# Two-layer graph attention: the second pass gathers rows per tile, and ScalarE copies them to the steps

## What was changed

The second pass gathers each tile once, into a ring of 18 quads of tiles. ScalarE copies the tile of each step from there into a ring of 12 quads of steps, three quads ahead, at the head of its turn; the ring place of each step's tile is a third row of the schedule, worked out on GpSimd in the node stage. GpSimd waits for each quad's landing before the last gather of the next quad and passes it on by a semaphore; a gather into a used slot waits for ScalarE's copies. The buffers for evicted sums shrink from 4 quads to 2. The indices now come from the host's `srcT`, so the transpose, copy and store of `index1` in the front stage are left out.

```diff
-RQ = 16
+RQ, RT = 12, 18
+BQ1 = 2
+FORE = 3
...
-        sp.dma_start(k.d_index1, index1[:, :]).then_inc(out, 16)
...
-                sp.dma_start(k.index1, k.d_index1).then_inc(index_in, 16)
+                sp.dma_start(k.index1[:, 0:sz.tiles], io["srcT"]).then_inc(index_in, 16)
+                sp.wait_ge(slotted, 1)
+                sp.dma_start(k.tile_block[2:3, :], slot_i).then_inc(index_in, 16)
...
             @block.gpsimd
             def _(pl):
-                for c in range(sz.quads):
-                    if c >= RQ:
-                        pl.wait_ge(sums, 2 * (c - RQ + 1))
+                def land(q):
+
+                    u, n = q % RT, min(QS, sz.tiles - q * QS)
+                    before = QS * ((sz.quads + RQ0 - 1 - u) // RQ0) if u < RQ0 else 0
+                    pl.wait_ge(rows_in[u], 16 * (before + QS * (q // RT) + n))
+                    pl.sem_inc(landed, QS)
+
+                far = (QS + sz.nb) // QS
+                for q in range(sz.tile_quads):
+                    if q >= RT:
+                        pl.wait_ge(expanded, min(q - RT + 1 + far, sz.quads))
                     apart(pl, k.passed)
-                    for t in range(QS):
+                    for t in range(min(QS, sz.tiles - q * QS)):
+                        if t == QS - 1 and q:
+                            land(q - 1)
                         nc.gpsimd.indirect_dma_start(
-                            rows[:, c % RQ * QS + t, :], None, k.d_table1,
-                            bass.IndirectOffsetOnAxis(ap=index1[:, c * QS + t:c * QS + t + 1], axis=0))\
-                            .then_inc(rows_in[c % RQ], 16)
+                            tiles[:, q % RT * QS + t, :], None, k.d_table1,
+                            bass.IndirectOffsetOnAxis(ap=index1[:, q * QS + t:q * QS + t + 1], axis=0))\
+                            .then_inc(rows_in[q % RT], 16)
+                if sz.tiles % QS:
+                    land(sz.tile_quads - 2)
+                land(sz.tile_quads - 1)
...
+                def expand(c):
+
+                    if c % 4 == 0:
+                        held["slots"] = load_steps(nc, k, ET.Activation, 2, c * QS, 4)
+                        _, held["last_tiles"] = nc.values_load_multi_w_load_instructions(
+                            k.tile_block[0:1, c * QS + QS - 1:(c + 4) * QS:QS], engines=(ET.Activation,), min_val=0,
+                            max_val=sz.tiles - 1)
+                    if c >= RQ:
+                        act.wait_ge(sums, 2 * (c - RQ + 1))
+                    act.wait_ge(landed, held["last_tiles"][c % 4] + 1)
+                    for t in range(QS):
+                        last = A.copy(rows[:, c % RQ * QS + t, :].unsqueeze(1), tiles[:, bass.ds(held["slots"][c % 4 * QS + t], 1), :])
+                    last.then_inc(expanded, 1)
+
                 def turn(c):
                     w, m = c - LAG, c - LQ
                     if live(c + 3):
                         distance(c + 3)
+                    if live(c + FORE):
+                        expand(c + FORE)
                     if live(w):
                         for h in range(2):
                             act.wait_ge(sums, 2 * w + h + 1)
-                            if h == 0 and w % 4 == 0 and w >= 8:
-                                act.wait_ge(added, w - 4)
-                                act.wait_ge(bound_out[w // 4 % 2], 16 * (w // 8))
+                            if h == 0 and w % BQ1 == 0 and w >= 2 * BQ1:
+                                act.wait_ge(added, w - BQ1)
+                                act.wait_ge(bound_out[w // BQ1 % 2], 16 * (w // (2 * BQ1)))
...
                     pe.wait_ge(oht_built, c + 1)
-                    pe.wait_ge(rows_in[c % RQ], 16 * QS * (c // RQ + 1))
+                    pe.wait_ge(expanded, c + 1)
```

More of the change, by code:

```diff
@@ L109, in __init__ @@
         self.joins = math.ceil((self.etiles + self.nb - 1) / JB) * JB
+        self.tile_quads = math.ceil(n_tiles / QS)
 def program(nc, io, sz):
@@ L138, in sb @@
             return ctx.enter_context(nc.sbuf_tensor(name, shape, dt))
-        self.tile_block = sb("tile_block", [2, S], I32)
+        self.tile_block = sb("tile_block", [3, S], I32)
         self.iden = sb("iden", [P, P])
@@ L174, in __init__ @@
         self.retired = []
-        self.gathered0 = [ctx.enter_context(nc.semaphore(f"gathered0{u}")) for u in range(RQ0)]
-        self.gathered = [ctx.enter_context(nc.semaphore(f"gathered{u}")) for u in range(RQ)]
+        self.gathered = [ctx.enter_context(nc.semaphore(f"gathered{u}")) for u in range(RT)]
         self.meta_in = ctx.enter_context(nc.semaphore("meta_in"))
@@ L186, in __init__ @@
         self.d_table0 = dr("d_table0", (nbp * BN * 2, 3 * D))
-        self.d_index1 = dr("d_index1", (P, S), I32)
         self.d_type2 = dr("d_type2", (S, P), BF16)
@@ L341, in schedule_out @@
         sp.wait_ge(sched, n)
-        sp.dma_start(k.tile_block[:, :], k.d_sched[:, :]).then_inc(late, 16)
+        sp.dma_start(k.tile_block[0:2, :], k.d_sched[:, :]).then_inc(late, 16)
         sp.wait_ge(type_rows, 1)
@@ L455, in edge_rows @@
     both_f = cut([P, C, P])
-    index1 = sb("index1", [P, S], I32)
     srcf = cut([P, C, P])
@@ L467, in edge_rows @@
     p_s = [banks[2 + u][:, :].rearrange("p (a b) -> p a b", b=P) for u in range(2)]
-    p_b = p_c
     vec, edge_major, ent_out, rows_done, ends_in, sched2, out, sched2_out, turned, kept, numbered = (sem(m) for m in (
@@ L556, in on_vector @@
         v(V.tensor_copy(k.part[:, :], no[:, :]))
-        for j, (dst, ps) in enumerate(((k.code, p_c), (index1, p_s), (k.index0, p_b))):
+        for j, (dst, ps) in enumerate(((k.code, p_c), (k.index0, p_s))):
             for u in range(2):
@@ L565, in on_tensor @@
         pe.wait_ge(kept, 1)
-        for src, ps in ((code, p_c), (srcf, p_s), (both_f, p_b)):
+        for src, ps in ((code, p_c), (both_f, p_s)):
             for u in range(2):
-                if src is both_f:
-                    pe.wait_ge(edge_major, u + 1)
                 for c in range(4 * u, min(4 * u + 4, C)):
@@ L593, in on_sync @@
                      allow_slow_non_contiguous=True).then_inc(sched2_out, 16)
-        sp.wait_ge(edge_major, 6)
+        sp.wait_ge(edge_major, 4)
         sp.wait_ge(out, 16 * 4)
         sp.sem_inc(emptied, 1)
-        sp.dma_start(k.d_index1, index1[:, :]).then_inc(out, 16)
     def join_tables(sp):
@@ L607, in joins_loaded @@
     def joins_loaded(sp):
-        sp.wait_ge(out, 16 * 8)
+        sp.wait_ge(out, 16 * 7)
     return dict(sync=on_sync, join_tables=join_tables, joins_loaded=joins_loaded, gpsimd=on_gpsimd, vector=on_vector, tensor=on_tensor,
@@ L914, in on_tensor @@
                 if b == 0:
-                    pe.wait_ge(edge_major, 6)
+                    pe.wait_ge(edge_major, 4)
                     pe.wait_ge(scaled_w, 1)
@@ L992, in load_steps @@
         k.tile_block[which:which + 1, bass.ds(s0, n)], engines=(eng,), min_val=0,
-        max_val=(k.sz.nb if which else k.sz.tiles) - 1, skip_runtime_bounds_check_because="clamped where it is worked out")
+        max_val=(k.sz.tiles, k.sz.nb, RT * QS)[which] - 1, skip_runtime_bounds_check_because="clamped where it is worked out")
     return vals
@@ L1043, in edges0 @@
         feat_in = [sem(f"feat_in{u}") for u in range(6)]
-        rows_in = k.gathered0
+        rows_in = k.gathered
         oht_built, times, points = sem("oht_built"), sem("times"), sem("points")
@@ L1495, in nodes0 @@
         types_out, types_in = sem("types_out"), sem("types_in")
-        index_in = sem("index_in")
+        index_in, place, slotted = sem("index_in"), sem("place"), sem("slotted")
+        tile_f, low = cut([1, sz.steps]), cut([1, sz.steps])
+        slot_i = cut([1, sz.steps], I32)
         x1_out, rows_out = [sem(f"x1_out{u}") for u in range(2)], [sem(f"rows_out{u}") for u in range(2)]
@@ L1531, in _ @@
                 sp.wait_ge(types_in, 16)
-                sp.wait_ge(index_in, 16)
+                sp.wait_ge(index_in, 32)
+            @block.gpsimd
+            def _(pl):
+                G = nc.gpsimd
+                p = Chain(pl, place)
+                ring = RT * QS
+                p(G.tensor_copy(tile_f, k.tile_block[0:1, :]))
+                p(G.tensor_scalar(slot_i, tile_f, 1.0 / ring, None, ALU.mult))
+                p(G.tensor_copy(low, slot_i))
+                p(G.tensor_scalar(low, low, -float(ring), None, ALU.mult))
+                p(G.tensor_tensor(tile_f, tile_f, low, ALU.add))
+                p(G.tensor_scalar(low, tile_f, 0.0, float(ring), ALU.is_lt, ALU.mult))
+                p(G.tensor_tensor(tile_f, tile_f, low, ALU.add))
+                p(G.tensor_scalar(low, tile_f, float(ring), -float(ring), ALU.is_ge, ALU.mult))
+                p(G.tensor_tensor(tile_f, tile_f, low, ALU.add))
+                G.tensor_copy(slot_i, tile_f).then_inc(slotted, 1)
             @block.vector
@@ L1860, in edges1 @@
         cut = Carve(k.pair)
+        tiles = cut([P, RT * QS, W])
```

(30 more changed lines are left out.)

## The program it belongs to

```python
x_src = (node_embeddings @ W_src + b_src).reshape(num_nodes, H, D)
x_dst = (node_embeddings @ W_dst + b_dst).reshape(num_nodes, H, D)
e = edge_emb[edge_type].reshape(-1, H, D)
combined = jax.nn.leaky_relu(x_src[src] + x_dst[dst] + e, negative_slope=0.2)
logits = jnp.einsum('ehd,hd->eh', combined, att)
mx = jax.ops.segment_max(logits, dst, num_segments=num_nodes)
...
ex = jnp.exp(logits - mx[dst])
sums = jax.ops.segment_sum(ex, dst, num_segments=num_nodes)
attn = ex / jnp.maximum(sums[dst], 1e-12)
msg = x_src[src] * attn[..., None]
agg = jax.ops.segment_sum(msg, dst, num_segments=num_nodes)
...
```

## The kernel as it stood

| | before |
|---|---|
| time, median of 3 | 2954.32 us (2951.77 to 2958.38) |
| profiled execution, its time | 2958.19 us |
| its span | 2956.5 us |
| PE busy | 2356.7 us, 80% |
| DVE busy | 2349.5 us, 79% |
| POOL busy | 1805.2 us, 61% |
| ACT busy | 1420.8 us, 48% |

### Its profile

The page is one execution under the profiler, slowest core; times in us unless marked ns, Lnnn a source line. Parts: engine busy times, 40 slices in busy tenths (PEclk is TensorE's granted clock), DMA queues, the critical chain, the costliest instruction groups (busy, mean ns, idle before and its releaser), DMA issues. The chain is left out here.

```text
span 2956.5 us, 49159 instructions
## 1 busy us (share of the span) xinstructions
PE 2356.7 (80%) x12193; PEld 1793.7 (61%) x12193; DVE 2349.5 (79%) x5939; ACT 1420.8 (48%) x4380; POOL 1805.2 (61%) x1904
## 2 busy tenths in 40 slices
PE   4884999999999999998699767777677766777766
PEld 1342777777777777776445456666566666666655
DVE  7654899999999999999678657767777777777768
ACT  2542555555555555555467553434343433343337
POOL 2003777777777777774300077777777777777745
PEclk9877999999999999999799988888888898888879
DMA  6677767677777777774201243333333333333231
GB/s 121 140 224 210 207 204 203 205 204 204 206 203 205 206 204 206 204 205 131 78 17 34 61 100 75 85 85 86 85 83 74 86 85 85 86 81 76 69 66 44
DMA packets 254566, 387.00 MB, mean 131 GB/s; under 512 B 71192, under 2 KB 170050, under 8 KB 250580
## 3 DMA queue, kind: packets, MB, share of 16 engines
q0 software_dynamic: 86432, 239.62, 30.1%
q1 hardware_dynamic: 133142, 130.82, 17.1%
q10 hardware_dynamic: 34718, 13.43, 1.9%
HBM read 342.74 MB, written 40.92 MB: 130 GB/s over the span
## 5 line engine op out<-in xcount | busy, mean ns | idle before, releaser
L1936 POOL DMA_INDIRECT pair<-d_table,pair x884 | 843.9, 955 | 518.4 <-issue 255.4
L1136 POOL DMA_INDIRECT pair<-d_table,index x884 | 841.7, 952 | 279.5 <-issue 256.8
L2097 PE MATMUL e_p_x<-pair,iden 128*128 128x264 f32 x884 | 333.3, 464 | 287.2 <-issue 219.9
L2054 ACT COPY pair<-e_p_r 122x264 f32<-122x264 f32 x442 | 165.1, 374 | 624.1 <-PE e_p_r L2123 619.2
L1367 PE MATMUL e_p_x<-big,e_oht 128*128 x1768 | 455.1, 380 | 0.0
L1367 PEld LDWEIGHTS e_p_x<-big,e_oht 128*128 128x128 f32 x1768 | 337.5, 191 | 45.7
L1962 DVE SCALAR_TENSOR_TENSOR e_prod<-e_p_x,e_att 128x512 f32<-128x512 f32 x221 | 152.8, 691 | 248.2 <-PE e_p_x L2099 223.9
L2097 PEld LDWEIGHTS e_p_x<-pair,iden 128*128 128x128 f32 x884 | 156.4, 221 | 317.8 <-issue 273.7
L2099 PEld LDWEIGHTS e_p_x<-big,e_oht 128*128 128x128 f32 x1768 | 321.9, 226 | 43.6
L2099 PE MATMUL e_p_x<-big,e_oht 128*128 x1768 | 321.4, 312 | 0.0
L1313 ACT COPY e_bound<-e_p_r 122x272 f32<-122x272 f32 x442 | 164.4, 384 | 324.5 <-PE e_p_r L1391 290.1
(11 more groups left out here) (391 smaller groups left out, 4146.3 us busy)
## 6 DMA issues: line engine op xcount, KB each, us to landing
e_node<-d_node SPq DMA_DIRECT2D x28, 960.0 KB
e_node<-d_node SPq DMA_DIRECT2D x111, 240.0 KB
d_table<-pair SPq DMA_DIRECT2D x54, 360.0 KB, 4.4
pair<-d_table,index POOLq DMA_INDIRECT x884
pair<-d_table,pair POOLq DMA_INDIRECT x884, 2.5
e_feat<-in_edge_attr ACTq DMA_DIRECT2D x442, 16.0 KB
e_feat<-in_edge_attr SPq DMA_DIRECT2D x442, 16.0 KB
e_gate<-d_gate SPq DMA_DIRECT2D x56, 64.5 KB
```

Of the source, the lines that this page charges most:

```text
L1136: nc.gpsimd.indirect_dma_start(rows[:, c % RQ0 * QS + t, 0:3 * D], None, k.d_table0, bass.IndirectOffsetOnAxis(ap=k.index0[:, c * QS + t:c ...
L1936: nc.gpsimd.indirect_dma_start(rows[:, c % RQ * QS + t, :], None, k.d_table1, bass.IndirectOffsetOnAxis(ap=index1[:, c * QS + t:c * QS + t ...
L2097: M(x[:, 2 * h:2 * h + 2, 0:W], k.iden[:, :], rows[:, r + 2 * h:r + 2 * h + 2, :], start=True, stop=False)
```

## Forecast, written ahead of the run

The prediction took GpSimd's gathers to bound the second pass: 2954 - 67 (fewer gathers) + 27 (late landings) + 5 (longer drain) - 2 (front stage) = 2917 us, range 2888 to 2950.

## Timing with the edit

New time over old: 1.015, so slower.

The changed kernel takes 3001.2 us (median of 4 runs, 2996.7 to 3003.8) against 2956.4 us: a ratio of 1.015, 95% interval 1.0128 to 1.0173. It is slower by 45 us. Its profiled execution has a span of 3002.1 us, to be read beside the 2956.5 us of the execution profiled before.

A forecast was written before the change was run, and what follows sets the result against it.

The forecast's parts named there:

- GpSimd bounds the second pass: Second pass: GpSimd's gathers, one per 1.259 us and 5.04 us per quad, set the pace; no other engine is full.
- 53 gathers fewer save 67 us: Second pass, GpSimd: 831 tiles against 884 steps remove 53 gathers of 1.259 us each, -67 us.
- ScalarE's copies cost at most 1.5 us per quad: Second pass, ScalarE: four more copies per quad on 2.03 us busy, together under 3.6 us, so GpSimd stays the path.
- The rival named in the prediction: Second pass: ScalarE's copies await landings, delay evictions and one-hots, and set quads at 5.2 us or more; 2998 us; slower 0.11.
- a late landing holds GpSimd about 1 us: Second pass, GpSimd's new wait: near a node-row load a landing takes 6 us against the wait's 5.0, holding it about 1 us.
- 27 loads of node rows give 27 us: Second pass, GpSimd's new wait: 27 loads of node rows at 1 us each, +27 us.
- The longest landing in the trace of before, 9.6 us: Second pass, gathers: cited as the longest landing, 9.6 us, beside the usual 2.5 us, which was said to cost nothing.
- the transposes left out in front give 2 us: Front stage: leaving out the transposes and the table, -2 us.
- the longer drain costs 5 us: End of the second pass: a longer drain from three quads of look-ahead, +5 us.

## Looking back

### Why the prediction was wrong

The forecast was 2917 us and faster; the kernel takes 3001.2 us and is slower by 1.5%.

The main cause: GpSimd, which sets the pace of the second pass, now waits there itself for a gather's landing, 5 us after that gather started, and when node rows are loaded just before it the landing takes longer than that, some 8.3 us in the stall that was read in detail. In the changed kernel this adds 95 us to the time between first and last gather, more than the 65 us that 53 fewer gathers save. With the wait put one quad later, 10 us after the gather's start instead of 5, and nothing else changed, the kernel took 2899.4 us, and its 831 gathers kept the old pace of 1.26 us. With only the wait added to the kernel before, that kernel took 2994.8 us, 41 us more.

Point by point:

- That GpSimd bounds the second pass, and that 53 gathers fewer save 67 us, was right. With the wait put one quad later, which removed the stalls, the gathers took 1046.7 us instead of 1112.1, 65 us less.
- That ScalarE's copies cost at most 1.5 us per quad and stay off the path was right. They took 0.91 us per quad (201 us in all); cut to 4 of 132 columns they left the time at 2996.7 us. The rival named in the prediction, that ScalarE's turn with the copies at its head becomes slower than GpSimd and sets the pace, was not what happened.
- That a late landing holds GpSimd about 1 us, and 27 loads of node rows give 27 us, is the step that failed. The mechanism was right; the term came to 95 us. It was too small for two reasons.
  - At the old distance between load and gather it was already short. The delay was read off one event of the kernel before: TensorE's quad came 3.5 us late, so the landing was put at 2.5 + 3.5 = 6 us, 1 us past a wait made 5.0 us on. There the quad's last gather had started 2.7 us after the load of node rows. With only the wait added to the kernel before, where the loads still go out 2 to 4 us ahead of a last gather, 28 stalls cost 42 us beyond the usual gaps, 1.5 us each. One thing left out of the estimate is that a landing must come earlier than 5.0 us: in the changed kernel a held gather starts 0.6 us after the copies which the landing's signal releases.
  - That distance does not hold for the new kernel. There ScalarE's turn starts on GpSimd's landing signal, and the load is issued at the end of a one-hot in that turn. So it falls again and again just ahead of a last gather, which meets the whole load: by 0.4 to 0.6 us in four of the five loads from 2209 to 2375 us, by 2.8 us in the fifth. The twelve stalls between 2000 and 2500 us are 2.6 to 5.3 us of idle time, 4.2 us in the mean, of which 0.3 is usual. With the loads issued after ScalarE's next step instead, the time from first to last gather was 60 us shorter and the kernel took 2946.5 us.

  The longest landing in the trace of before, 9.6 us, was cited and then not used as the bound it was: 9.6 less 5.0 is 4.6 us a load, 27 times that is 124 us, and the sum would have been 3014 us instead of 2917. From 2000 to 2600 us the longest was 8.3 us, which by the same working gives 89 us.
- That the transposes left out in front give 2 us missed. The first gather starts 9.5 us later than before. Some 4.5 us of it lie in the node stage: its first store came 58.1 us after the indices' load before (1466.4 to 1524.6) and 62.6 us after (1471.3 to 1533.9). In it GpSimd now works out the ring places for 22 us beside VectorE's work. Of VectorE's instructions in these 22 us six took longer than before, by 4.3 us in sum: the largest is one of its four products of two SBUF operands, 2.55 us instead of 0.66; the other three, after GpSimd had ended, kept 0.66 us (the mean of the four went from 0.66 to 1.13 us). The other 5 us lie ahead of that stage and vary between executions: with the same front and node stages the first gather started at 1693.8 to 1708.5 us in the changed kernel and its variants, and at 1692.3 and 1689.0 us in the kernel before and in that kernel with only the wait added. What they are was not tried.
- That the longer drain costs 5 us was about right: 6.5 us from the last gather to the end.

VectorE's products in the node stage, before and after (line, work, count, busy us and mean ns, idle before), and then single rows of the changed kernel: another product that ran beside GpSimd, the long one, and the next of its line (start, duration, work):

```profile
L1593 DVE TENSOR_TENSOR pair<-pair 128x480 f32<-128x480 f32 x4 | 2.6, 657 | 0.1
```

```profile
L1610 DVE TENSOR_TENSOR pair<-pair 128x480 f32<-128x480 f32 x4 | 4.5, 1130 | 0.1
```

```profile
1475.98 2.44 POOL L1543 TENSOR_SCALAR pair<-pair 1x896 f32<-1x896 f32 x1
...
1477.55 0.68 DVE L1584 TENSOR_TENSOR pair<-w_wf,n_red 128x512 f32<-128x512 f32 x1
...
1489.82 2.06 POOL L1548 TENSOR_TENSOR pair<-pair 1x896 f32<-1x896 f32 x1
1489.85 2.55 DVE L1610 TENSOR_TENSOR pair<-pair 128x480 f32<-128x480 f32 x1
...
1504.99 0.66 DVE L1610 TENSOR_TENSOR pair<-pair 128x480 f32<-128x480 f32 x1
```

The Trainium skill, page "SBUF — State Buffer", section "SBUF: two separate sides", says that a VectorE instruction with two SBUF inputs and a GpSimd instruction that reads SBUF exclude each other from a shared pair of ports for the whole instruction. The row at 1489.85 agrees: the product started 0.03 us after GpSimd's instruction of 2.06 us and ended 0.52 us after it. Not all rows do: another product of two SBUF operands, at 1477.55, lay wholly within a GpSimd instruction (1475.98 to 1478.42) and took 0.68 us, as against 0.69 before. That this lock is the reason was not tested.

That a load delays the gathers is shown by the halved load: 62 us less between first and last gather, with the loads still 0.3 to 0.6 us ahead of a last gather. The Trainium skill, page "DMA: Bandwidth & Descriptors", section "Queues, rings and completion order", says that each DMA engine takes turns between its queues, one packet at a time. The runs do not show these turns. What they show is that the gather held by a landing starts 9.3 us after the load's issue where the late gather came 0.4 us behind the load, and 9.9 us after it where it came 3 us behind.

### What to carry to other kernels

When the engine that sets the pace takes over a wait which another engine used to make, size that wait by the longest completion in the trace, not by the median or by one event, leave room for the time between a landing and the next instruction, and ask how far ahead of its use the data was needed: here one quad more of distance turned a loss of 45 us into a gain of 54. And when a change ties the start of a bulk transfer to the same signal as a short one, their distance in time is no longer that of the old trace: work it out anew, from the signal to each of the two issues.

### What the runs showed of the hardware

- An indirect gather of 128 rows of 528 bytes landed 2.5 us after its issue in the median, and at most 8.3 us after it when 960 KB of node rows had been issued 0.4 us earlier, a landing that left GpSimd idle for 4.21 us. With the load at half the size the longest such idle time in the stretch read, 2200 to 2330 us, was 2.16 us.
- A gather that was held by a landing started 0.6 us after the copies which that landing's signal released (2217.78 and 2218.39).
- A wait of GpSimd whose semaphore is already there costs nothing that can be seen: the gap between two gathers was 0.30 us with and without a wait or an increment between them, in the kernels read here; and a gather's pace came out at 1.26 us from 1112.1 us for 884 and from 1046.7 us for 831.
